# A gated cross-attention block with routed experts: twice-normalised tokens turned through DRAM and VectorE instead of TensorE

## The chip, the cores and the metric

The kernel runs on 1 core of one Trainium2 chip. The metric is the device time of one execution in microseconds; the time before is the median of three runs. The profile is one further execution, read by the hardware profiler; its own time stands in the table below.

## What is computed

A block with two residual parts over `x` (32 batches of 224 tokens with 512 channels) and a context of 750 rows per batch:

```python
x = x + tanh(g_xattn[0]) * xattn(layernorm(x), ctx_1024, ...)   # attention, (x + attended) @ Wo.T + bo
x = x + tanh(g_ffn[0])   * ffn(layernorm(x), ...)               # routed experts

# in ffn: 32 experts x 4 sets, groups of 32 consecutive tokens
logits = einsum('bntd,des->bntes', grouped, Wc) + bc + tie
perm = (logits == max(logits, over the 32 tokens of a group))
permuted = einsum('bntd,bntes->bnesd', grouped, perm)           # then W1, relu, W2, and back by perm
```

The change concerns the product `grouped @ Wc`, 224 tokens by 512 channels by 128 choices (32 experts x 4 sets) for each batch. Its operand is the token after the second layernorm, called twice-normalised here.

## The kernel before

The program has three stages, one after the other: `attention_and_routing` (about 1,296 us of the span), `experts_up` and `experts_down`. The change touches the first alone.

`attention_and_routing` first prepares products of the weights (`weights`), and then runs one step per batch, 34 in all (s = -1 to 32), most of them in a hardware loop of two steps. A step works on three batches at once: s, whose scores, softmax and value sums are made (`now`); s + 1, which is loaded, turned and multiplied by the weights (`nxt`); and t = s - 1, whose result is normalised a second time and routed (`tail`). A fourth, s + 2, has its `x` normalised and its context blocks loaded (`after`). Steps 1 to 30 have `tail`, `now` and `nxt`.

There is no scheduler: each engine runs its own list, written out by hand, and waits on semaphores. Every list is worked through strictly in its order. A product of two float32 operands is made of three passes (`three`, L827 to L829) over high and low halves. ScalarE copies a result from PSUM as the high half (names with H) and VectorE subtracts it for the low half (names with L).

On TensorE a step is: `scores(0)`, transposes of the next `xn`, `scores(1)`, `queries(0)`, the transposes of the twice-normalised tokens `xn2` (`turn_tokens`, L837, eight of them into two PSUM banks), `queries(1)`, the transposes of `probs` (L910), the first half of the direct output, the routing product (L922: `wc` with `xn2T`, four matmuls), the value sums `sums(0)` and `sums(1)`, the second half of the direct output, and the value product with `w_vo` for both token tiles, which waits for `oTL`.

VectorE, in the second half of a step, has the low halves of `probsT` (L705), the 32x32 block transposes of the context `ctx_blocks` (L718, four, one ahead of the `probsT` subtractions and three behind), `add_direct(0)` (L738), the selection of the routed tokens from the logits (L790, L793, L795), the gate shares (L801, L804), `oTL` of the first half (L730), `ctxTL` (L723, four), the statistics of the next `xn` (L175, L178), `oTL` of the second half (L730) and the normalisation of `xn` (L183).

GpSimd adds a bias to `x` (L572), makes reciprocal deviations (L188, L190) and, once the statistics of `xn` are there, the six `ctxL` subtractions (L579). These are the last readers of `ctx_raw`.

All loads and stores are issued by SP, on one hardware queue. Per step: the stores of `x` to `x2` (L507, printed as `x_scratch`), the next `ctx_raw` after the `ctxL` subtractions (L164; 125 rows of 6 x 2 KB, 1,500 KB in one DMA), the next `x` (L157), the stores of the tokens' fp16 halves (L520, `halves`), the next `xn` (L161) and four loads of context blocks (L169). Tiles of 224 tokens go as 128 and 96 rows. At the end of the stage SP loads the halves of all tokens back (`tok`, L540 and L534).

The profile prints the buffer `xn2` as `xn` where it stands on VectorE, ScalarE or TensorE (the numbers behind names are left out).

Of the kernel before, what the change touches and what calls it, by code (L numbers as in the profile page):

```python
# [13 lines left out]
P = 128  # L14
# [86 lines left out]
def attention_and_routing(nc, sh, a, scratch, carried):  # L101
# [14 lines left out]
    EARLY = (B - 1) * Q // P  # L116

    with ExitStack() as es:
# [73 lines left out]
        def weights():  # L192
            with ExitStack() as ws:
# [37 lines left out]
                with nc.Block() as block:  # L231
                    @block.sync
                    def _(sp):
# [10 lines left out]
                        sp.dma_start(wc[:, :, :], a["L0_ffn_Wc"].rearrange("(t p) e s -> p t (e s)", p=P)).then_inc(small, 16)  # L244
# [78 lines left out]
                    def _(act):  # L323
# [13 lines left out]
                        act.wait_ge(small, 16 * 7)  # L337
# [8 lines left out]
                    def _(dve):  # L346
# [11 lines left out]
                        dve.wait_ge(small, 16 * 7)  # L358
# [35 lines left out]
        xn2T = sb("xn2T", [P, DT, Q])  # L394
# [21 lines left out]
        xn2T_ready, xn2T_copied = sem("xn2T_ready"), sem("xn2T_copied")  # L416
# [14 lines left out]
        def bank(n, rows=P, cols=BANK):  # L431
# [4 lines left out]
        FILLS = ([("xnT", n, 1) for n in range(2)] + [("xn2T", n, -1) for n in range(2)] + [("pT", n, 0) for n in range(3)]  # L436
                 + [("logits", 0, -1)])
        FREED = {"xn2T": (xn2T_copied, 2), "logits": (logits_read, 1), "pT": (pT_low, 3), "xnT": (xnT_low, 2)}

        def ring(kind, n):  # L440
            at = next(f for f, (k, m, _) in enumerate(FILLS) if (k, m) == (kind, n))
            return at, 4 + at % 4
# [6 lines left out]
        def wait_ring(pe, step, kind, n):  # L449

            at, _ = ring(kind, n)
            back = 0
            while True:
                at -= 4
                if at < 0:
                    at, back = at + len(FILLS), back + 1
                k, m, off = FILLS[at]
# [39 lines left out]
        with nc.Block() as block:  # L497
            @block.sync
            def _(sp):
                def one(s, par):  # L500
# [84 lines left out]
            def _(act):  # L585
                def one(s, par):
# [82 lines left out]
            def _(dve):  # L669
                def one(s, par):  # L670
# [72 lines left out]
                    if tail:  # L743

                        dve.wait_ge(rstd2, ev(t, 1))
                        if not isinstance(s, int) or t >= 1:
                            dve.wait_ge(halves_out, 32 * t)
                            dve.wait_ge(xn2T_ready, ev(t - 1, 2, 1))
# [31 lines left out]
                    if now:  # L780
                        for n in range(3):
                            low_pair(pTL, pTH, "pT", s, 3, n, pT_high, pT_low, KP)
                    if nxt:
                        turn_ctx(range(1, DT))
                        add_direct(0)
                    if tail:
# [10 lines left out]
                    if now:  # L797

                        for q, (_, n) in enumerate(QT):
                            dve.wait_ge(probs_ready, ev(s, 2, q))  # L800
                            dve.reciprocal(share[0:n, q, 0:1], total[0:n, q:q + 1]).then_inc(recip, 1)  # L801
                        for q, (_, n) in enumerate(QT):
                            dve.wait_ge(recip, ev(s, 2, q))
                            dve.tensor_scalar(share[0:n, q, 1:2], share[0:n, q, 0:1], gate[0:n, :], None, ALU.mult).then_inc(share_ready, 1)  # L804
                        oT_lows(0)
                    if nxt:
                        ctxT_lows(range(DT))
# [15 lines left out]
            def _(pe):  # L823
# [17 lines left out]
                def one(s, par):  # L841
# [75 lines left out]
                    if tail:  # L917
                        pe.wait_ge(xn2T_copied, ev(t, 2, 1))
                        wait_ring(pe, s, "logits", 0)
                        _, bk = ring("logits", 0)  # L920
                        for d in range(DT):
                            mm = pe.matmul(bank(bk, P, Q), wc[:, d, :], xn2T[:, d, :], start=(d == 0), stop=(d == DT - 1))  # L922
                        mm.then_inc(logits_ready, 1)
                    if now:
                        pe.wait_ge(pT_low, ev(s, 3, 2))
                        pe.wait_ge(ctx_low, ev(s, KC, KC - 1))
                        sums(0)
                        sums(1)
# [663 lines left out]
def flamingo_gated(nc, a, out):  # L1592
# [3 lines left out]
        "halves": nc.dram_tensor("halves_scratch", [sh.B, sh.Q, sh.DT, 2, P], F16, kind="Internal").ap(),  # L1596
        "choices": nc.dram_tensor("choices_scratch", [P, sh.T], F16, kind="Internal").ap(),
# [30 lines left out]
```

## Time and profile before

| | us |
|---|---|
| time, median of 3 runs | 1766.67 (1766.28 to 1772.16) |
| profiled execution, its own time | 1768.54 |
| its span, first to last instruction | 1766.8 |
| TensorE busy | 1638.6 (93%) |
| VectorE busy | 1244.2 (70%) |
| ScalarE busy | 737.5 (42%) |
| GpSimd busy | 490.6 (28%) |
| mean granted TensorE clock | 0.97 of full speed |
| DMA, mean | 133 GB/s |

The span and the engines' busy times come from the page of the profile. A wait is put down to the semaphore that came last. A timeline row gives the start and the duration of instructions that follow each other, and in square brackets how long the engine had stood idle before them and for whom. For DMAs on SP, the row is the time in which SP issues them; when their data has landed is told by the rows on DMA issues, and by those who wait.

### The profile page before, as it was taken

To read this page: it belongs to the slowest core of one execution; us is meant where nothing else is said; L and a number is where in the kernel's file an instruction comes from. 1 tells how busy PE (TensorE), PEld (TensorE's weight loads), DVE (VectorE), ACT (ScalarE), POOL (GpSimd) and SP (SyncE) were. 2 spreads that over 40 slices of the span, in tenths; PEclk is the share of its full clock that TensorE was granted. 3 is DMA by queue.
4 is the path that set the end of the run, shared out by engine and by line. 5 is a ranking of instruction groups with operands and counts; after the bars stand their busy time and mean duration, and the time that the engine had idled before them with its cause. 6 is when DMAs were issued, how large, how long until landed. Compare 5 with 4: busy or idle time off the path is not lost. (4 is left out here: it accounts for less than half of the span.)

```text
span 1766.8 us, 44820 instructions
## 1 busy us (share of the span) xinstructions
PE 1638.6 (93%) x17696; PEld 1431.9 (81%) x17696; DVE 1244.2 (70%) x2043; ACT 737.5 (42%) x1335; POOL 490.6 (28%) x555
## 2 busy tenths in 40 slices
PE   8899999999999999999999999999559995698898
PEld 5798999988999989999989999889448774566565
DVE  5688777888778887778887778886324442876666
ACT  3344344443444443444443444434124342455454
POOL 1324322324323234223233223243033330211110
PEclk9999999999999999999999999999779998799999
DMA  7345454445454455444455454452973228445454
GB/s 208 91 112 141 132 140 139 118 118 141 128 143 136 111 129 139 127 143 130 111 138 132 138 141 118 117 142 75 270 186 102 73 72 165 96 141 168 128 147 138
DMA packets 288127, 235.05 MB, mean 133 GB/s; under 512 B 41296, under 2 KB 232016, under 8 KB 287888
## 3 DMA queue, kind: packets, MB, share of 16 engines
q1 hardware_dynamic: 288016, 233.38, 49.8%
q8 instruction: 94, 1.54, 0.4%
q14 instruction: 17, 0.14, 0.0%
HBM read 183.79 MB, written 49.55 MB: 132 GB/s over the span
## 5 line engine op out<-in xcount | busy, mean ns | idle before, releaser
L579 POOL TENSOR_TENSOR ctxL<-ctx_raw,ctxH 125x512 fp32r<-125x512 f32 x192 | 255.9, 1371 | 8.3 <-ACT ctxH L664 8.3
L595 ACT ACTIVATE probs<-ps,exp_shift 128x750 f32<-128x750 f32 x64 | 56.8, 888 | 416.7 <-DVE exp_shift L697 416.7
L827 PE MATMUL ps<-probsTL,ctxH 125*128 125x224 f32 x768 | 215.9, 281 | 0.3 <-DVE probsTL L705 0.3
L572 POOL TENSOR_TENSOR x<-x,out_bias_row 128x512 f32<-128x512 f32 x64 | 81.2, 1292 | 482.0 <-DMA x<-in_x 474.3
L828 PE MATMUL ps<-probsTH,ctxL 125*128 125x224 f32 x768 | 211.3, 275 | 0.0
L829 PE MATMUL ps<-probsTH,ctxH 125*128 125x224 f32 x768 | 209.6, 273 | 0.0
L827 PE MATMUL ps<-ctxTL,atH 128*96 128x376 f32 (+1 forms) x512 | 173.5, 339 | 6.3 <-DVE x L738 6.3
L828 PE MATMUL ps<-ctxTH,atL 128*96 128x376 f32 (+1 forms) x512 | 172.6, 337 | 0.0
L829 PE MATMUL ps<-ctxTH,atH 128*96 128x376 f32 (+1 forms) x512 | 172.1, 336 | 0.0
L1530 PE MATMUL ps_down<-w2T,hidden_wide 64*64 64x128 f32 x3584 | 121.0, 282 | 51.8 <-DVE w2T L1462 29.0
L1442 ACT ACTIVATE stage<-ps_down 128x512 f32<-128x512 f32 x224 | 122.2, 640 | 108.1 <-PE ps_down L1530 106.6
L1530 PEld LDWEIGHTS ps_down<-w2T,hidden_wide 64*64 64x64 f32 x3584 | 104.6, 138 | 75.6 <-issue 72.6
L1481 DVE STREAM_TRANSPOSE answers<-stage 128x4096 f32<-128x4096 f32 x28 | 127.9, 4570 | 46.0 <-ACT stage L1442 45.9
L827 PEld LDWEIGHTS ps<-probsTL,ctxH 125*128 125x128 f32 x768 | 147.5, 192 | 0.8 <-DVE probsTL L705 0.8
L828 PEld LDWEIGHTS ps<-probsTH,ctxL 125*128 125x128 f32 x768 | 147.5, 192 | 0.0
L829 PEld LDWEIGHTS ps<-probsTH,ctxH 125*128 125x128 f32 x768 | 147.5, 192 | 0.0
L1160 DVE TENSOR_SCALAR chosen<-ps_up 128x512 f32<-128x512 f32 x112 | 77.5, 692 | 99.1 <-PE ps_up L1237 99.1
L827 PE MATMUL ps<-xnTL,w_qkH 128*128 128x224 f32 x512 | 142.5, 278 | 1.4 <-DVE xnTL L705 1.4
L828 PE MATMUL ps<-xnTH,w_qkL 128*128 128x224 f32 x512 | 140.4, 274 | 0.0
L829 PE MATMUL ps<-xnTH,w_qkH 128*128 128x224 f32 x512 | 140.4, 274 | 0.0
L615 ACT ACTIVATE ctxTH<-ctx_blocks 128x750 fp32r<-128x750 f32 x128 | 106.8, 834 | 79.6 <-DVE ctx_blocks L718 75.8
L1237 PEld LDWEIGHTS ps_up<-pick,tok 128*128 128x128 f16 x3584 | 110.6, 99 | 23.8 <-issue 22.5
(143 smaller groups left out, 3978.9 us busy)
## 6 DMA issues: line engine op xcount, KB each, us to landing
ctx_blocks<-in_ctx SPq DMA_DIRECT2D x128, 375.0 KB, 6.5
ctx_raw<-in_ctx SPq DMA_DIRECT2D x32, 1500.0 KB
x_pairs<-x_scratch SPq DMA_DIRECT2D x56, 256.0 KB, 3.6
out<-x_pairs SPq DMA_DIRECT2D x56, 256.0 KB, 2.3
tok<-halves_scratch SPq DMA_DIRECT2D x4, 3456.0 KB, 27.6
xn<-in_x SPq DMA_DIRECT2D x32, 256.0 KB, 3.2
x<-in_x SPq DMA_DIRECT2D x32, 256.0 KB, 5.6
x_scratch<-x SPq DMA_DIRECT2D x32, 256.0 KB, 3.1
```

The costliest lines, as they stand in the source:

```text
L572: pool.tensor_tensor(xv, xv, out_bias_row[0:n, :], ALU.add).then_inc(bias_added, 1)
L579: pool.tensor_tensor(ctxL[:, c, :], ctx_raw[:, c, :], ctxH[:, c, :].bitcast(F32), ALU.subtract).then_inc(ctx_low, 1)
L595: act.activation(probs[0:n, q, :].rearrange("p (a b) -> p a b", b=KH), score_view(q), ACT.Exp, bias=shift[0:n, q, 1:2], scale=SCALE, accum ...
L615: act.activation(ctxTH[:, m, :].rearrange("p (n j) -> p n j", j=KJ), ctxB[:, :, m, 0:KJ], ACT.Copy).then_inc(ctxT_high, 1)
L827: pe.matmul(out, lh, rl, start=first, stop=False)
L828: pe.matmul(out, ll, rh, start=False, stop=False)
L829: return pe.matmul(out, lh, rh, start=False, stop=last)
L1160: eng.tensor_scalar(dst, src, 1.0 / UP, None, ALU.mult).then_inc(moved[1], 1)
L1237: mm = pe.matmul(out, tok[:, t, tt, h, :], rhs, start=(h == 1), stop=(h == 0))
L1442: act.activation(stage[:, q % 2, :, j0:j0 + KB, :].rearrange("p d j e -> p j d e"), ps[:, n % RING, :].rearrange("p (j d e) -> p j d e", j ...
L1481: dve.transpose(answers[:, q // 2, at, :, :].rearrange("p d n e -> p d e n"), stage[:, q % 2, :, :, :].rearrange("p d j e -> p d e j")).th ...
L1530: mm = pe.matmul(out.rearrange("p (y t e) -> p t y e", t=2, e=2), wide[par][at, g, :, :].rearrange("p e n -> p (e n)"), w2T[at, g, q * QW: ...
```

## The change

The second normalisation's result `xn2` is no longer transposed by TensorE. SP stores it to a new DRAM scratch (224 x 512 float32, 448 KB), waits until both stores have landed, and loads it back with four DMAs as `xn2B`: partition 32a + j holds token 32n + j, channels 128a to 128a + 127, for the seven groups n. One VectorE `transpose` of 128x896, in place, then turns every 32x32 block, so that partition 32a + i holds channel 128a + 32m + i of all tokens. `wc` is loaded in the order of channels that fits this, with four DMAs for one. ScalarE's copies of `xn2T` are gone, and the PSUM banks that the transposes took are given to others (`FILLS`, `ring`). On TensorE the routing product goes from ahead of `sums(0)` to between `sums(0)` and `sums(1)`; on VectorE the selection goes behind `ctxTL`. The three new semaphores are `xn2_out` (stores landed), `xn2_blocks_in` (loads landed) and `xn2_turned`.

```diff
@@ weights, SP (ScalarE and VectorE then wait for small at 16 * 10 where it was 16 * 7) @@
-                        sp.dma_start(wc[:, :, :], a["L0_ffn_Wc"].rearrange("(t p) e s -> p t (e s)", p=P)).then_inc(small, 16)
+                        for blk in range(4):
+                            wc_v = a["L0_ffn_Wc"].rearrange("(a m i) e s -> a i m (e s)", a=4, m=DT)[blk]
+                            sp.dma_start(wc[32 * blk:32 * blk + 32, :, :], wc_v).then_inc(small, 16)
...
@@ attention_and_routing @@
+    xn2B_v = scratch["xn2"].rearrange("(n j) (a c) -> a j n c", j=32, a=4)
...
-        FILLS = ([("xnT", n, 1) for n in range(2)] + [("xn2T", n, -1) for n in range(2)] + [("pT", n, 0) for n in range(3)]
-                 + [("logits", 0, -1)])
+        FILLS = [("xnT", 0, 1, 4), ("xnT", 1, 1, 5), ("pT", 0, 0, 6), ("pT", 1, 0, 7), ("pT", 2, 0, 4), ("logits", 0, -1, 5)]
...
@@ SP, behind load_x @@
                     if tail:
+                        if not isinstance(s, int) or t >= 1:
+                            sp.wait_ge(logits_ready, ev(t - 1, 1))
+                        for q, (q0, n) in enumerate(QT):
+                            sp.wait_ge(xn2_ready, ev(t, 2, q))
+                            sp.dma_start(scratch["xn2"][q0:q0 + n, :], xn2[0:n, q, :]).then_inc(xn2_out, 16)
                         for q, (q0, n) in enumerate(QT):
                             sp.wait_ge(half_low, ev(t, 2, q))
                             sp.dma_start(scratch["halves"][t, q0:q0 + n], halves[0:n, q, :, :, :]).then_inc(halves_out, 16)
+                        sp.wait_ge(xn2_out, 32 * t + 32)
+                        for blk in range(4):
+                            sp.dma_start(xn2B[32 * blk:32 * blk + 32, :, :, :].rearrange("p n m i -> p n (m i)"), xn2B_v[blk]).then_inc(xn2B_in, 16)
...
@@ ScalarE @@
-                    if tail:
-                        for h in range(2):
-                            high_pair(xn2T, "xn2T", t, 2, h, xn2T_ready, xn2T_copied)
...
@@ VectorE, behind the probsT subtractions (the selection goes from behind add_direct(0) to behind ctxT_lows) @@
+                    if tail:
+                        dve.wait_ge(xn2B_in, 64 * ev(t, 1))
+                        dve.transpose(xn2B[:, :, :, :], xn2B[:, :, :, :]).then_inc(xn2_turned, 1)
...
@@ TensorE @@
-                    if tail:
-                        pe.wait_ge(xn2_ready, ev(t, 2, 1))
-                        turn_tokens(xn2, "xn2T", s, xn2T_ready)
...
                         sums(0)
+                    if tail:
+                        pe.wait_ge(xn2_turned, ev(t, 1))
+                        wait_ring(pe, s, "logits", 0)
+                        _, bk = ring("logits", 0)
+                        for d in range(DT):
+                            mm = pe.matmul(bank(bk, P, Q).rearrange("p (n j) -> p n j", j=32), wc[:, d, :], xn2B[:, :, d, :], start=(d == 0), stop=(d == DT - 1))
+                        mm.then_inc(logits_ready, 1)
+                    if now:
                         sums(1)
```

SP's queue in step 1, from the load of the next `ctx_raw` to the next `xn`, before:

```order
L164 DMA ctx_raw<-in_ctx 125x6x512 [waits ctx_low]
L157 DMA x_76<-in_x 128x512 [waits xn2_ready,x_out0]
L157 DMA x_76<-in_x 96x512
L520 DMA halves_scratch<-token_halves 128x1024 [waits half_low]
L520 DMA halves_scratch<-token_halves 96x1024 [waits half_low]
L161 DMA xn<-in_x 128x512 [waits keydot,xnT_ready]
```

and now:

```order
L166 DMA ctx_raw<-in_ctx 125x6x512 [waits ctx_low]
L159 DMA x_76<-in_x 128x512 [waits xn2_ready,x_out0]
L159 DMA x_76<-in_x 96x512
L528 DMA xn_scratch<-xn_537 128x512 [waits xn2_ready]
L528 DMA xn_scratch<-xn_537 96x512 [waits xn2_ready]
L531 DMA halves_scratch<-token_halves 128x1024 [waits half_low]
L531 DMA halves_scratch<-token_halves 96x1024 [waits half_low]
L534 DMA xn_blocks<-xn_scratch 32x7x128 [waits xn2_out]
L534 DMA xn_blocks<-xn_scratch 32x7x128 x3
L163 DMA xn<-in_x 128x512 [waits keydot,xnT_ready]
```

The two new stores (`xn_scratch`) stand behind `ctx_raw` and `x`, and the new loads (`xn_blocks`) with their wait stand ahead of the next `xn`.

VectorE in the same step, from the `probsT` subtractions to the gate shares, before:

```order
L705 TENSOR_TENSOR probsTL<-ps,probsTH 125x448 [waits pT_high] x3
L718 STREAM_TRANSPOSE ctx_blocks<-ctx_blocks 128x25x32 [waits ctx_blocks_in]
L718 STREAM_TRANSPOSE ctx_blocks<-ctx_blocks 128x25x32 x2
L738 SCALAR_TENSOR_TENSOR x_76<-ps,gate,x_76 128x512 [waits bias_added,direct_ready]
L790 SCALAR_TENSOR_TENSOR logits<-ps,bc,tie 128x224 [waits logits_ready]
```

and now, as far as the selection:

```order
L716 TENSOR_TENSOR probsTL<-ps,probsTH 125x448 [waits pT_high] x3
L796 STREAM_TRANSPOSE xn_blocks<-xn_blocks 128x896 [waits xn2_blocks_in]
L729 STREAM_TRANSPOSE ctx_blocks<-ctx_blocks 128x25x32 [waits ctx_blocks_in]
L729 STREAM_TRANSPOSE ctx_blocks<-ctx_blocks 128x25x32 x2
L749 SCALAR_TENSOR_TENSOR x_76<-ps,gate,x_76 128x512 [waits bias_added,direct_ready]
L804 RECIPROCAL gate_over_sum<-prob_sum 128x1 [waits probs_ready]
L804 RECIPROCAL gate_over_sum<-prob_sum 96x1 [waits probs_ready]
L807 TENSOR_SCALAR gate_over_sum<-gate_over_sum,gate 128x1 [waits recip]
L807 TENSOR_SCALAR gate_over_sum<-gate_over_sum,gate 96x1 [waits recip]
L741 TENSOR_TENSOR oTL<-ps,oTH 128x448 [waits oT_high]
L734 TENSOR_TENSOR ctxTL<-ctx_blocks,ctxTH 128x750 [waits ctxT_high] x4
L815 SCALAR_TENSOR_TENSOR logits<-ps,bc,tie 128x224 [waits logits_ready]
```

The new transpose, with its wait for the four loads, stands ahead of three of the context transposes and all that follows, and the selection (from L815 on) has moved behind `ctxTL`.

## Rows read from the trace of the kernel before

**Rows 1.** The page, busy us (share of the span) and instructions of TensorE.
```profile
PE 1638.6 (93%) x17696; PEld 1431.9 (81%) x17696; DVE 1244.2 (70%) x2043; ACT 737.5 (42%) x1335; POOL 490.6 (28%) x555
```
**Rows 2.** Waits, 130 to 1260 us: who for whom, total us, times, longest.
```profile
POOL x L572 <- DMA x<-in_x: 458.7, 29, 16.9
...
PEld ps L827 <- DVE oTL L730: 15.4, 30, 1.5
```
**Rows 3.** Timeline of TensorE: start, duration, line, operation, tiles, forms, count.
```profile
677.24 0.95 PE L837 MATMUL ps<-ident,xn 128*128 128x128 f32 x8
677.97 0.35 PE L827 MATMUL ps<-xnTL,w_qkH 128*128 128x224 f32 x1
...
684.84 1.67 PE L922 MATMUL ps<-xn2T,wc 128*128 128x224 f32 x8
686.19 0.43 PE L827 MATMUL ps<-probsTL,ctxH 125*128 125x224 f32 x1
```
**Rows 4.** Timeline of VectorE in the same step.
```profile
685.21 2.77 DVE L718 STREAM_TRANSPOSE ctx_blocks<-ctx_blocks 128x800 f32<-128x800 f32 x3
...
691.20 0.63 DVE L730 TENSOR_TENSOR oTL<-ps,oTH 128x448 fp32r<-128x448 f32 x1 [0.83 <-ACT oTH L620]
...
696.33 0.41 DVE L178 BATCH_NORM_AGGREGATE mean_var<-bn_stats 128x2 f32<-128x6 f32 x2
696.66 0.59 DVE L730 TENSOR_TENSOR oTL<-ps,oTH 128x448 fp32r<-128x448 f32 x1
```
**Rows 5.** Timeline of GpSimd, 645 to 690 us.
```profile
648.01 2.53 POOL L572 TENSOR_TENSOR x<-x,out_bias_row 128x512 f32<-128x512 f32 x2 [15.96 <-DMA x<-in_x]
...
660.48 8.01 POOL L579 TENSOR_TENSOR ctxL<-ctx_raw,ctxH 125x512 fp32r<-125x512 f32 x6
...
685.54 2.54 POOL L572 TENSOR_TENSOR x<-x,out_bias_row 128x512 f32<-128x512 f32 x2 [15.89 <-DMA x<-in_x]
```
**Rows 6.** Timeline of SP's queue, issues of one step.
```profile
668.69 0.30 SPq L164 DMA_DIRECT2D ctx_raw<-in_ctx  x1
672.50 2.21 SPq L157 DMA_DIRECT2D x<-in_x  x2
675.49 1.35 SPq L520 DMA_DIRECT2D halves_scratch<-token_halves  x2
681.80 0.90 SPq L161 DMA_DIRECT2D xn<-in_x  x2
```
**Rows 7.** Windows: length, busy us by engine, clock, DMA share, GB/s.
```profile
670.00:675.00 5.00, 5.00 (x34) 4.75 (x33) 4.06 (x8) 3.65 (x6) 0.00 (x0) 1.00 0.31 112
...
679.00:682.00 3.00, 3.00 (x30) 3.00 (x29) 2.37 (x7) 2.23 (x6) 0.00 (x0) 1.00 0.33 127
```
**Rows 8.** DMA issues, whole span: count, KB each, median us to landing.
```profile
ctx_blocks<-in_ctx SPq DMA_DIRECT2D x128, 375.0 KB, 6.5
...
halves_scratch<-token_halves SPq DMA_DIRECT2D x32, 256.0 KB, 3.7
...
x_scratch<-x SPq DMA_DIRECT2D x32, 192.0 KB, 2.1
halves_scratch<-token_halves SPq DMA_DIRECT2D x32, 192.0 KB, 10.0
```
**Rows 9.** SP's queue at the end of the attention stage.
```profile
1289.35 0.94 SPq L520 DMA_DIRECT2D halves_scratch<-token_halves  x2
1294.47 1.34 SPq L534 DMA_DIRECT2D tok<-halves_scratch  x2
```
**Rows 10.** Timeline of SP's queue at the start, the last small load.
```profile
14.44 0.65 SPq L246 DMA_DIRECT2D bc<-in_L_ffn_bc  x1
```
**Rows 11.** Timeline of ScalarE at the start, after its wait for the small loads.
```profile
17.90 0.20 ACT L338 ACTIVATE gate<-g_raw 128x1 f32<-128x1 f32 x1
```
**Rows 12.** Windows in the second to last step, columns as in rows 7.
```profile
1239.00:1241.00 2.00, 0.39 (x2) 0.39 (x3) 0.48 (x3) 1.42 (x4) 0.00 (x0) 0.66 0.34 98
1241.00:1243.00 2.00, 2.00 (x11) 2.00 (x11) 0.56 (x1) 1.32 (x3) 0.00 (x0) 0.50 0.65 193
```

More of the change, by code:

```diff
@@ L336, in _ @@
                             act.activation(split["Wv"][0][:, h, :], raw["Wv"][:, h, :], ACT.Copy).then_inc(split_high, 1)
-                        act.wait_ge(small, 16 * 7)
+                        act.wait_ge(small, 16 * 10)
                         act.activation(gate[:, :], g_raw[:, :], ACT.Tanh).then_inc(gate_done, 1)
@@ L357, in _ @@
                             dve.tensor_tensor(lo[:, h, :], raw[name][:, h, :], hi[:, h, :].bitcast(F32), ALU.subtract).then_inc(split_low, 1)
-                        dve.wait_ge(small, 16 * 7)
+                        dve.wait_ge(small, 16 * 10)
                         for n, col in enumerate((2, 1)):
@@ L393, in attention_and_routing @@
         halves = sb("token_halves", [P, 2, DT, 2, P], F16)
-        xn2T = sb("xn2T", [P, DT, Q])
+        xn2B = sb("xn2_blocks", [P, Q // 32, DT, 32])
         logits = sb("logits", [P, NB, G])
@@ L432, in bank @@
             return ps[0:rows, n * BANK:n * BANK + cols]
-        FILLS = ([("xnT", n, 1) for n in range(2)] + [("xn2T", n, -1) for n in range(2)] + [("pT", n, 0) for n in range(3)]
-                 + [("logits", 0, -1)])
-        FREED = {"xn2T": (xn2T_copied, 2), "logits": (logits_read, 1), "pT": (pT_low, 3), "xnT": (xnT_low, 2)}
+        FILLS = [("xnT", 0, 1, 4), ("xnT", 1, 1, 5), ("pT", 0, 0, 6), ("pT", 1, 0, 7), ("pT", 2, 0, 4), ("logits", 0, -1, 5)]
+        FREED = {"logits": (logits_read, 1), "pT": (pT_low, 3), "xnT": (xnT_low, 2)}
         def ring(kind, n):
-            at = next(f for f, (k, m, _) in enumerate(FILLS) if (k, m) == (kind, n))
-            return at, 4 + at % 4
+            at = next(f for f, (k, m, _, _) in enumerate(FILLS) if (k, m) == (kind, n))
+            return at, FILLS[at][3]
         def exists(step, batch_off):
@@ L449, in wait_ring @@
         def wait_ring(pe, step, kind, n):
-            at, _ = ring(kind, n)
+            at, bk = ring(kind, n)
             back = 0
             while True:
-                at -= 4
+                at -= 1
                 if at < 0:
                     at, back = at + len(FILLS), back + 1
-                k, m, off = FILLS[at]
+                k, m, off, other = FILLS[at]
+                if other != bk:
+                    continue
                 if isinstance(step, int) and step - back < -1:
@@ L785, in one @@
                         add_direct(0)
+                    if now:
+                        for q, (_, n) in enumerate(QT):
+                            dve.wait_ge(probs_ready, ev(s, 2, q))
+                            dve.reciprocal(share[0:n, q, 0:1], total[0:n, q:q + 1]).then_inc(recip, 1)
+                        for q, (_, n) in enumerate(QT):
+                            dve.wait_ge(recip, ev(s, 2, q))
+                            dve.tensor_scalar(share[0:n, q, 1:2], share[0:n, q, 0:1], gate[0:n, :], None, ALU.mult).then_inc(share_ready, 1)
+                        oT_lows(0)
+                    if nxt:
+                        ctxT_lows(range(DT))
                     if tail:
@@ L796, in one @@
                                           best[:, :].unsqueeze(2).broadcast_to([P, NB, G]), ALU.is_equal).then_inc(perm_ready, 1)
[L797 to L807, printed above, removed]
                     if after:
@@ L916, in one @@
                         out_tile(0, 0, (xnTH, xnTL), (woH, woL), direct_ready)
[L917 to L923, printed above, removed]
                     if now:
@@ L927, in one @@
                         sums(0)
+                    if tail:
[5 more added lines that the diff above has]
+                        mm.then_inc(logits_ready, 1)
+                    if now:
                         sums(1)
```

5 lines of the change are left out of this document (3 added, 2 removed).

## The prediction

> **What bounds the kernel now.** I read the page's busy times first: TensorE is busy 93% of the span [rows 1]. Then the waits of the attention stage, which tell whether anything holds it: in 1,130 us TensorE's weight loads wait 15.4 us in 30 waits for `oTL`, half a microsecond a step, while GpSimd waits 458.7 us for `x` from DRAM, 29 times and up to 16.9 us [rows 2]. So a step is bound by TensorE's own work, VectorE stands right behind it, and a load needs far longer than its size suggests, hidden so far. One step takes 37.5 us (the `x` addition starts at 648.01 and at 685.54, [rows 5]), and 30 of the 34 steps have all parts, with a next batch loaded and an earlier one routed (s = 1 to 30).
>
> Next, the timelines of one such step. TensorE does the eight transposes of the twice-normalised tokens in 0.73 us (677.24 to 677.97) and the routing product in 1.35 us (684.84 to 686.19) [rows 3]. VectorE's second `oTL`, for which the value product waits, ends at 696.66 + 0.59 = 697.25 [rows 4]: with the half microsecond above, VectorE is level with TensorE there.
>
> Last, the DMA queue, as the change sends data through DRAM and back within one step. SP issues `ctx_raw` at 668.69, `x` from 672.50, the token halves from 675.49 [rows 6]; all are on one queue. After 670 the engines' mean busy share is 0.31 and, from 679 to 682, 0.33 at 127 GB/s: about 5 of 16 engines work and 11 have nothing left, though neither `x` nor the halves are complete [rows 7]. GpSimd gets `x` at 685.54 only, 16.85 us after `ctx_raw` went out [rows 5]. The second store of the halves lands 10.0 us after its issue (median); the same size of `x_scratch`, with no `ctx_raw` ahead, takes 2.1 [rows 8]. I read this as a line: `ctx_raw` (1,500 KB) sits on 5 engines, and what is issued behind it in the same queue has a share on those 5 that waits. The 3.7 us of the first halves store doesn't speak against it, as both stores count on one semaphore and the 11 free engines of both can fill the first count.
>
> The Trainium skill, "DMA: Bandwidth & Descriptors", section "Why a DMA increments its semaphore by 16 and not by 1", says that such a DMA runs on the largest divisor up to 16 of the outer dimension: 125 rows give 5 engines, 128, 96 or 32 rows give 16. The share of 0.33 agrees.
>
> **The change part by part, per full step.**
> Removed: 0.73 us of TensorE, and ScalarE's two copies of `xn2T`. ScalarE is busy 2.23 of 3 us in that stretch [rows 7] and waits for TensorE and VectorE in the rest, so that is nothing.
> Moved: the routing product goes behind the first half of the value sums, the selection (three VectorE instructions) behind the `ctxTL` subtractions. Both keep their length.
> Added on VectorE: one block transpose of 128x896. Three of 128x800 take 2.77 us [rows 4], 0.92 each; by elements 1.03 us.
> Added on SP: two stores (448 KB together), a wait until they have landed, four block loads (448 KB). They stand after `x`, and behind the wait are the next `xn` load (issued at 681.80 before, [rows 6], needed only for statistics about 14 us later) and `ctx_blocks`, later still: no cost.
>
> When do the blocks arrive? The new stores are issued from 674.7 (672.50 + 2.21), behind `ctx_raw` and `x`: exactly the halves' place in the line. The halves' second store is issued at 675.49 + 1.35 - 0.4 = 676.4 and lands 10.0 us later, at 686.4 [rows 6, 8]. So the new stores land at 686.4, and SP's wait ends there. Then four loads: three earlier issues of 0.37 us are 1.1 us, and the last needs 2.1 us at least (`x_scratch`, quiet queue) and 6.5 at most (`ctx_blocks`, the same 512-byte pieces but over three times the bytes) [rows 8]: 3.2 to 7.6 us. I take 4.2, nearer to the low row, since each load has only 112 KB, plus about 1 us for the halves, which now go between. The blocks are in at 690.6.
>
> VectorE wants them where its next instruction now is `ctx_blocks`, at 685.21 [rows 4]. It stands 5.4 us, with everything behind it on its queue: three `ctx_blocks` transposes, `oTL`, `ctxTL`, statistics of the next `xn`, and the `oTL` that the value product needs. Of the added 1.03 us, about 0.4 of the 0.83 us of idle time before the first `oTL` [rows 4] is taken back (ScalarE's copies follow the later transposes). So 5.4 + 1.0 - 0.4 = 6.0 us. Nothing absorbs this: the 0.73 us saved on TensorE end in its wait for `oTL`, beside the routing product's wait for the blocks.
>
> Does the next step recover? No, the delay closes a loop: statistics, which ended at 696.33 + 0.41 = 696.74, or 659.24 one step earlier, release GpSimd's `ctxL` (8.01 us, [rows 5]), which frees `ctx_raw` for the load at 668.69, 9.45 us later. From there 17.7 us to the landing at 686.4, 4.2 to the blocks, and 696.74 - 685.21 = 11.5 plus 1.03 less 0.4, or 12.2, back to the statistics: 9.45 + 17.7 + 4.2 + 12.2 = 43.55 us against 37.5. The step becomes this loop, and TensorE is no longer its bound.
>
> 30 steps x 6.0 = **180 us**. With the ends of the landing time, 3.2 and 7.6 us, it is 5.0 and 9.4 a step, 150 and 282 us.
>
> Step 31 loads no `ctx_raw`, so its round trip should hide. The last step: the halves' stores are issued from 1289.35 and land by 1294.47, when SP goes on [rows 9]. The new stores take that place, then 4.2 for the blocks, 1.0 for the turn, 2.7 for the product at the lower clock (twice 1.35) and about 1.3 for the selection, less 1.3 that SP still needed in before for its last two loads [rows 9]: **8 us**, 4 to 11. At the start `wc` comes in four loads and the wait for the small loads covers all; the wait was just met (the last of these is issued at 14.44, ScalarE goes on at 17.9), and three issues of about 0.65 delay it by 2 us, partly under TensorE's work: **1 us**, 0 to 2 [rows 10, 11].
>
> Sum: 1768.5 + 180 + 8 + 1 = 1957.5, against the profiled execution's own time; the median shown is 1.9 us lower, so 1956.
>
> **The rivals.**
> *The round trip is hidden after all.* For it: the first halves store's 3.7 us [rows 8], if that is a real landing. Stores issued from 674.7 (672.50 + 2.21, [rows 6]) to about 676 would land by 680, and loads at the same price, with 1.1 us of issues, by 684.8, just before 685.21. VectorE's 1.03 us less its whole 0.83 us of idle time move `oTL` by 0.2 us a step: 6 us, with 9 at the ends 1768.5 + 6 + 9 - 2 = 1782. Against it: GpSimd's 685.54. By the Trainium skill, "DMA: Bandwidth & Descriptors", section "Anatomy of one DMA — SWDGE (gpsimd) path", a transfer costs 2.0 us plus its bytes at 436 GB/s, so an estimate of 3.05 us for 448 KB and 6.1 for there and back; it would make the same 1782. The 16.85 us of `x`, with as many bytes, disagree.
> *Faster.* The blocks come in time, and VectorE's added time vanishes in idle time that the rows don't price, so that TensorE's 0.73 us count: 30 x 0.73 = 22 less, 9 more at the ends, 1768.5 - 22 + 9 - 2 = 1754. It decides if blocks land before 685.2 and `oTL` no later than TensorE, now 0.7 us earlier. TensorE already waits for `oTL` today [rows 2], which speaks against.
> *Much slower: TensorE's clock.* It would now stand 2 to 3 us twice a step, before the routing product and before the value product. At 1239 to 1241 it was busy 0.39 of 2 us, and the granted clock went to 0.66 there and to 0.50 (the 1.2 GHz level) in 1241 to 1243 [rows 12]. That loses 2 x 0.34 + 2 x 0.5 = 1.7 us of its work; if it happens in each step and delays what frees `ctx_raw`, 30 x 1.7 = 51 more: 2007. Against it: a late TensorE has slack in the loop above, which does not pass through it.
>
> **How the numbers follow.** The forecast has 0.78, with a range of its own from 1905 (landing low, some of it hidden) to 2000; the clock 0.10; the hidden trip 0.08; faster 0.04. The range that holds 8 in 10 takes in the clock rival: 1905 to 2020. The bound for "same" is 0.5%, about what a measurement of this kernel can tell from no change. The hidden trip, 0.9% above, may end within that bound: I give 0.03 of it to same. Faster 0.04, same 0.03, slower 0.93.
>
> **What would show it.** VectorE's transpose of the blocks should be preceded by about 5.4 us of idle time in each step, ended by the block loads; SP's block loads should be issued some 17.7 us after `ctx_raw`; the step should be about 43.5 us; TensorE should wait for that transpose and for `oTL`. Idle time of nothing there, with a step of 37.7, makes the hidden trip right. A granted clock well below 1 inside steps shows the third rival. The prediction is wrong if the stores don't wait behind `ctx_raw`.

## The result, and the profile after

The kernel after takes **1939.28 us** (median of 4 runs, 1936.27 to 1952.04) against 1768.7 for the kernel before on the same chip: a ratio of 1.0977 [1.0923, 1.103]. 1956 was predicted, with a range of 1905 to 2020. The profiled execution took 1936.27 us, 167.7 more than the profiled one of before.

The page's busy times of the kernel after, beside [rows 1]:

```profile
PE 1660.4 (86%) x17440; PEld 1433.0 (74%) x17440; DVE 1277.7 (66%) x2075; ACT 705.7 (36%) x1271; POOL 490.1 (25%) x555
```

TensorE has 256 instructions less (the transposes) and yet 22 us more busy time; its share of the longer span falls from 93% to 86%, so it stands far more than before.

The waits of the kernel after, 130 to 1400 us (who for whom: total us, times, longest), beside [rows 2]:

```profile
POOL x L586 <- DMA x<-in_x: 445.0, 29, 16.0
...
DVE xn_blocks L796 <- DMA xn_blocks<-xn_scratch: 140.7, 30, 6.0
PEld ps L841 <- DVE oTL L741: 89.3, 30, 3.3
...
PEld ps L937 <- DVE xn_blocks L796: 49.2, 30, 3.0
```

New is VectorE's wait for the blocks: 30 times, 140.7 / 30 = 4.69 us each. Behind it TensorE waits twice a step, for the turned blocks (1.6 us) and for `oTL` (3.0 us; 0.5 before).

SP's queue in one step of the kernel after, beside [rows 6] (start, duration, line, transfer, count):

```profile
713.36 0.29 SPq L166 DMA_DIRECT2D ctx_raw<-in_ctx  x1
718.59 1.03 SPq L159 DMA_DIRECT2D x<-in_x  x2
719.72 1.18 SPq L528 DMA_DIRECT2D xn_scratch<-xn  x2
721.58 1.34 SPq L531 DMA_DIRECT2D halves_scratch<-token_halves  x2
731.10 1.79 SPq L534 DMA_DIRECT2D xn_blocks<-xn_scratch  x4
...
756.46 0.30 SPq L166 DMA_DIRECT2D ctx_raw<-in_ctx  x1
```

The stores go out at 719.72 and have landed at 731.10, when SP goes on to the block loads: 17.74 us after `ctx_raw`. Their landing times, beside [rows 8] (KB each, median us to landing):

```profile
xn_blocks<-xn_scratch SPq DMA_DIRECT2D x128, 112.0 KB, 2.5
...
xn_scratch<-xn SPq DMA_DIRECT2D x32, 192.0 KB, 10.3
```

VectorE in the same step, beside [rows 4]:

```profile
703.50 0.41 DVE L180 BATCH_NORM_AGGREGATE mean_var<-bn_stats 128x2 f32<-128x6 f32 x2
...
711.91 0.75 DVE L691 SCALAR_TENSOR_TENSOR x<-ps,gate_over_sum,x 96x512 f32<-96x512 f32 x1 [1.31 <-PE ps L843]
...
735.05 1.11 DVE L796 STREAM_TRANSPOSE xn_blocks<-xn_blocks 128x896 f32<-128x896 f32 x1 [3.92 <-DMA xn_blocks<-xn_scratch]
736.08 2.76 DVE L729 STREAM_TRANSPOSE ctx_blocks<-ctx_blocks 128x800 f32<-128x800 f32 x3
...
740.17 0.62 DVE L741 TENSOR_TENSOR oTL<-ps,oTH 128x448 fp32r<-128x448 f32 x1 [0.26 <-ACT oTH L634]
...
746.63 0.41 DVE L180 BATCH_NORM_AGGREGATE mean_var<-bn_stats 128x2 f32<-128x6 f32 x2
746.96 0.59 DVE L741 TENSOR_TENSOR oTL<-ps,oTH 128x448 fp32r<-128x448 f32 x1
```

And TensorE behind it, beside [rows 3]:

```profile
736.21 1.78 PE L937 MATMUL ps<-xn_blocks,wc 128*128 128x224 f32 x8 [0.68 <-DVE xn_blocks L796]
...
747.60 0.50 PE L841 MATMUL ps<-w_voL,oTH 128*128 128x512 f32 x1 [2.80 <-DVE oTL L741]
```

The step follows the loop of the prediction. `mean_var` ends at 747.04, GpSimd's `ctxL` releases the next `ctx_raw` at 756.46 (9.42 later). The load before that went out at 713.36, and from there it is 17.74 to the landing, 3.95 to the turn at 735.05, and 11.99 to `mean_var` at 747.04. The sum is 43.10 us. The mean over the whole stage agrees; GpSimd's addition of `x`, all instances of that line (count; min/median/max ns; first and last start):

```profile
L586 POOL TENSOR_TENSOR x<-x,out_bias_row x58: 1262/1283/1302, 167.9 to 1376.3; 128x512 f32<-128x512 f32 x29, 96x512 f32<-96x512 f32 x29
```

Two halves a step: (1376.3 - 167.9 - 1.3) / 28 = **43.11 us** a step. In the kernel before it is 37.52 by the same reading (160.0 to 1211.8), so 5.59 a step and 168 us in 30. The rest of the stage is at its ends. SP's queue at the end, beside [rows 9]:

```profile
1464.14 1.80 SPq L534 DMA_DIRECT2D xn_blocks<-xn_scratch  x4
1465.98 1.33 SPq L548 DMA_DIRECT2D tok<-halves_scratch  x2
1474.22 3.94 SPq L1084 DMA_DIRECT2D w<-in_L_ffn_W  x4
```

In the kernel before, behind what [rows 9] show:

```profile
1296.47 2.09 SPq L1072 DMA_DIRECT2D w<-in_L_ffn_W  x4
```

From where the stores have landed to the first weights of the next stage (`w`) it was 2.0 us before (1294.47 to 1296.47) and is 10.1 now (1464.14 to 1474.22): 8.1 more. The attention stage ends 1474.22 - 1296.47 = 177.75 us later. The expert stage behind it, whose code is the same, took 470.3 us in the profile of before and 460.3 in this one; over all profiles of this study it lies between 460 and 470, so these two profiles differ by 10 us that come from there, and that the 168 us of the steps equal the whole difference of 167.7 is chance. What causes the spread is open.

### The profile page after: what moved, and what is told of

It is laid out like the page before. It is cut to its first block and busy times, and to the rows that moved or that the text cites. A ratio compares the mean times of both kernels' runs of the same rounds, so it can differ in the third digit from the quotient of the medians.

```text
span 1934.5 us, 44539 instructions
## 1 busy us (share of the span) xinstructions
PE 1660.4 (86%) x17440; PEld 1433.0 (74%) x17440; DVE 1277.7 (66%) x2075; ACT 705.7 (36%) x1271; POOL 490.1 (25%) x555
## 3 DMA queue, kind: packets, MB, share of 16 engines
q8 instruction: 94, 1.54, 0.3%
## 5 line engine op out<-in xcount | busy, mean ns | idle before, releaser
L841 PE MATMUL ps<-probsTL,ctxH 125*128 125x224 f32 x768 | 222.5, 290 | 28.9 <-DVE probsTL L716 28.9
L841 PE MATMUL ps<-w_voL,oTH 128*128 128x512 f32 (+1 forms) x256 | 113.8, 444 | 76.8 <-DVE oTL L741 76.8
L190 POOL TENSOR_SCALAR var_eps<-mean_var 128x2 f32<-128x2 f32 x64 | 12.3, 192 | 547.8 <-DVE mean_var L180 497.9
L796 DVE STREAM_TRANSPOSE xn_blocks<-xn_blocks 128x896 f32<-128x896 f32 x32 | 35.6, 1111 | 168.4 <-DMA xn_blocks<-xn_scratch 168.4
## 6 DMA issues: line engine op xcount, KB each, us to landing
tok<-halves_scratch SPq DMA_DIRECT2D x4, 3456.0 KB, 27.2
```

Of the source, the lines that this page charges most:

```text
L841: pe.matmul(out, lh, rl, start=first, stop=False)
```

## The experiments

Each kernel was compared with the kernel before on the same chip, whose medians were 1768.7 us (first row of the table), 1766.56 (the next four), 1765.97 (the four behind them) and 1770.48 (the last two). "Step" is read from GpSimd's addition of `x` as above.

| Kernel | median us | ratio to before | step us |
|---|---|---|---|
| after | 1939.28 | 1.0977 [1.0923, 1.103] | 43.11 |
| after, `ctx_raw` split | 1856.52 | 1.0497 [1.0469, 1.0525] | 40.42 |
| before, `ctx_raw` split | 1776.99 | 1.0053 [1.0034, 1.0072] | 37.82 |
| after, ScalarE's queue | 1966.43 | 1.1124 [1.1098, 1.115] | 44.3 |
| after, deferred | 1750.50 | 0.9898 [0.987, 0.9927] | 36.68 |
| after, split, addition held | 1776.28 | 1.0058 [1.004, 1.0077] | 37.75 |
| after, blocks from the input | 1767.81 | 1.001 [0.9991, 1.0029] | 37.69 |
| before, split, addition held | 1767.44 | 1.0002 [0.9986, 1.0017] | 37.55 |
| before, late selection | 1767.37 | 1.0008 [0.9991, 1.0025] | 37.52 |
| deferred, transposes back | 1782.52 | 1.0065 [1.0039, 1.009] | 37.47 |
| deferred, split, addition held | 1752.85 | 0.9904 [0.9874, 0.9934] | 36.68 |

**Is it the line behind `ctx_raw`?** The load of 125 rows is made as 112 and 13 rows, in the kernel after and, as a control, in the kernel before.

```diff
-            sp.dma_start(ctx_raw[:, :, :], ctx_v[b]).then_inc(ctx_in, 16)
+            src = ctx_v[b]
+            sp.dma_start(ctx_raw[0:112, :, :], src[0:112, :, :]).then_inc(ctx_in, 16)
+            sp.dma_start(ctx_raw[112:KP, :, :], src[112:KP, :, :]).then_inc(ctx_in, 16)
...
-                        act.wait_ge(ctx_in, 16 * ev(f, 1))
+                        act.wait_ge(ctx_in, 32 * ev(f, 1))
```

> The changed kernel, with the load of ctx_raw in two DMAs, 112 rows and 13 rows, in place of one of 125 rows; nothing else. Theory (the line): ctx_raw occupies 5 of the 16 DMA engines for about 12 us and the new stores, on the same queue, wait there. With 112 rows on 16 engines its share per engine falls from 300 KB to below 100, so x should reach GpSimd about 8 us after ctx_raw is issued instead of 16.7, the new stores should land about 8 us earlier, and VectorE's idle time before the transpose of the blocks (4.7 us a step) should go. Step 37.5 to 38.0 us instead of 43.1, time 1770 to 1800. Rival (the trip): the way to DRAM and back takes that long by itself, whatever stands ahead; then the step stays near 43 and the time at 1935 to 1945. Rival (the order): VectorE's added transpose and the moved product cost the time; then the idle time goes but the step stays above 41 and the time above 1880.

> The kernel before, with the load of ctx_raw in two DMAs of 112 and 13 rows; nothing else. The line: GpSimd's wait for x falls by about 8 us a step, but nothing that sets the step waited for it, so the time stays at 1762 to 1775. If the slow load cost the kernel before anything, it would be below 1755, and then the first experiment would not tell of the change alone.

SP's queue of the kernel after with the split:

```profile
716.49 0.34 SPq L167 DMA_DIRECT2D ctx_raw<-in_ctx  x1
...
721.24 0.85 SPq L530 DMA_DIRECT2D xn_scratch<-xn  x2
...
728.09 1.79 SPq L536 DMA_DIRECT2D xn_blocks<-xn_scratch  x4
```

The stores have landed 11.6 us after `ctx_raw` instead of 17.74, with the same bytes and the same order of issue, and VectorE's wait for the blocks, 30 times before, has left its list but for the last step. So the line is real: how long what is stored behind the 125-row load waits depends on how that load is cut. About half of the loss is gone, and no more: 1856.52 lies outside the 1770 to 1800 that this theory expected, and the step is 40.4 us, not 37.5. Something else has come in its place. The split by itself costs the kernel before 0.5% (1776.99, above the expected 1762 to 1775), too little to be it. The kernel after with the split, VectorE's dot product of `xn` with the key bias, all instances, and the same of the kernel before below it:

```profile
L785 DVE CUSTOM_DVE_ANT_0 dot_junk<-xn,key_bias_row x64: 681/1536/1774, 57.5 to 1296.2; 128x512 f16<-128x512 f32 x32, 96x512 f16<-96x512 f32 x32
```

```profile
L772 DVE CUSTOM_DVE_ANT_0 dot_junk<-xn,key_bias_row x64: 680/685/689, 51.3 to 1206.5; 128x512 f16<-128x512 f32 x32, 96x512 f16<-96x512 f32 x32
```

Its median went from 0.685 to 1.54 us. GpSimd's addition, median 1.29 us before, takes 1.73 in the same kernel; at 727.01 it starts 10.5 us after `ctx_raw` (16.85 before, [rows 5, 6]) and so falls on the two dot products at 727.85 and 728.99. In the order of the kernel before, the late `x` had kept the two apart. VectorE's `probsTL` comes late by this, and TensorE's value sums wait 68.3 us in total for it, against 26.5 in the kernel after. TensorE's windows of the kernel after with the split (columns as in rows 7; the number ahead of the last two is the granted clock):

```profile
772.00:774.00 2.00, 0.76 (x5) 0.77 (x6) 2.00 (x4) 0.40 (x1) 0.00 (x0) 0.91 0.30 114
774.00:776.00 2.00, 2.00 (x11) 2.00 (x11) 2.00 (x4) 0.89 (x2) 0.00 (x0) 0.50 0.00 0
```

TensorE stands 2.35 us for `probsTL` before 773.24, and its clock is at 0.50, the 1.2 GHz level, in the two microseconds from 774. The Trainium skill, "SBUF — State Buffer", section "SBUF: two separate sides", says that a VectorE operation with two operands in SBUF and a GpSimd operation that reads SBUF take one port pair in turns, each for its whole instruction. The trace agrees for the most part: the two additions and the two dot products take 2.54 and 1.37 us when apart, 3.91 together, and here 3.53 from the first start to the last end (727.01 to 730.54), so they run in turns but for about 0.4 us. That the port is the reason is the page's account; the runs show that the two lengthen each other and, below, what it costs.

**Is that collision all that the split still lost?** GpSimd's addition waits for the dot product as well, in both kernels with the split.

```diff
                         pool.wait_ge(x_in[1 - par], x_arrived(s + 1, 1 - par))
+                        pool.wait_ge(keydot, ev(s + 1, 2, 1))
```

> The kernel after with ctx_raw loaded as 112 and 13 rows, and GpSimd's addition of x now also waiting for VectorE's dot product (keydot) of the batch, so that the two don't run at the same time. Theory (what the split still lost against 37.5 us a step is this collision, which makes the dot product about twice as long and the weights late): a step of 37.7 to 38.2 us, the run 1775 to 1815. Rival (the order of the routing product behind its blocks costs the rest): a step of 40 to 40.5, the run 1845 to 1865.

> The kernel before with ctx_raw loaded as 112 and 13 rows, and GpSimd's addition of x also waiting for the dot product. Theory (the split alone made the kernel before 0.5% slower because the earlier addition fell beside the dot product): 1760 to 1772. Rival (the second DMA or the smaller pieces cost it): 1774 to 1780.

After: 1776.28 us and a step of 37.75. Before: 1767.44, a ratio of 1.0002, so the 0.5% that the split cost there was the collision too. Both theories hold: of the change's 9.8%, the way `ctx_raw` is loaded and one wait account for all but 0.6%. The waits of the kernel after with both, 130 to 1400 us:

```profile
POOL x L589 <- DVE query_key_bias L786: 347.5, 29, 12.0
...
DVE xn_blocks L799 <- DMA xn_blocks<-xn_scratch: 30.6, 7, 28.8
```

The addition now waits for VectorE, not for `x`, and the blocks are waited for seven times, 28.8 of the 30.6 us in the last step. TensorE's windows over the full steps tell what the collision had cost, first with the split alone, then with the addition held too:

```profile
160.00:1210.00 1050.00, 990.01 (x6333) 899.50 (x6333) 838.15 (x1480) 392.57 (x702) 332.27 (x312) 0.96 0.59 144
```

```profile
160.00:1210.00 1050.00, 1023.71 (x6779) 925.23 (x6778) 860.64 (x1583) 418.06 (x747) 343.57 (x336) 1.00 0.63 154
```

With the split alone TensorE stands 60.0 of 1,050 us, 2.3 a step, and with the addition held 26.3, 0.9 a step. The mean clock is 0.96 against 1.00, about 42 us of full speed or 1.6 a step. These 1.4 and 1.6 us, together 3.0 by an estimate from rounded clocks, are about the 2.67 us by which the steps differ.

**Does the turn itself cost anything?** The block loads are issued a step early and read rows of the input, so that they wait for no store; the stores are still made. The routing then works on rows of the input in place of the twice-normalised tokens.

```diff
-                        sp.wait_ge(xn2_out, 32 * t + 32)
-                        for blk in range(4):
-                            sp.dma_start(... xn2B[32 * blk:32 * blk + 32] ..., xn2B_v[blk]).then_inc(xn2B_in, 16)
...
+                    if now:
+                        if tail:
+                            sp.wait_ge(logits_ready, ev(t, 1))
+                        for blk in range(4):
+                            sp.dma_start(... xn2B[32 * blk:32 * blk + 32] ..., xB_v[s, blk]).then_inc(xn2B_in, 16)
```

> The kernel after, its block loads issued a step early and read from the input x instead of from the stored tokens, so that VectorE's turn and the routing product stand where they stand after the change but nothing waits for a store or a load. Part of the computation is changed: the routing uses rows of the input, not the twice-normalised ones. The stores are still made. Theory (the wait for the trip through DRAM is the price): the price of the hidden trip, 1775 to 1800, a step of 37.5 to 38.3 us. Rival (the turn and the new order themselves cost): over 1850.

1767.81 us, 1.001 [0.9991, 1.0029], a step of 37.69: below the low end of what was expected. VectorE at the same place of that kernel:

```profile
688.66 1.09 DVE L799 STREAM_TRANSPOSE xn_blocks<-xn_blocks 128x896 f32<-128x896 f32 x1
689.68 2.75 DVE L732 STREAM_TRANSPOSE ctx_blocks<-ctx_blocks 128x800 f32<-128x800 f32 x3
...
693.82 0.62 DVE L744 TENSOR_TENSOR oTL<-ps,oTH 128x448 fp32r<-128x448 f32 x1 [0.31 <-ACT oTH L637]
```

No wait before the turn, and 0.31 us left of the 0.83 of idle time ahead of `oTL`. The turn, the moved product and the moved selection, with the transposes gone, come to 0.17 us more a step; nearly the whole price of the steps is the wait for the trip.

**Would another queue do?** The stores and the block loads are issued by ScalarE, whose queue has no `ctx_raw` in it.

```diff
-                            sp.dma_start(scratch["xn2"][q0:q0 + n, :], xn2[0:n, q, :]).then_inc(xn2_out, 16)
+                            act.dma_start(scratch["xn2"][q0:q0 + n, :], xn2[0:n, q, :]).then_inc(xn2_out, 16)
...
+                        act.wait_ge(xn2_out, 32 * t + 32)
+                        for blk in range(4):
+                            act.dma_start(... xn2B[32 * blk:32 * blk + 32] ..., xn2B_v[blk]).then_inc(xn2B_in, 16)
```

> The changed kernel, with the two stores of the twice-normalised tokens and the four block loads issued by ScalarE, on its queue, instead of SP; ctx_raw stays on SP's queue in one DMA of 125 rows. The line, if it stands in SP's queue: the other queue gets its share of the 5 engines between the packets of ctx_raw, the stores land some 3 to 5 us after their issue, the blocks before VectorE wants them, and the time is 1770 to 1805 (six DMA issues lie on ScalarE, up to 3 us a step of its time). The line, if it stands in the engines whatever queue a DMA is from: the stores still land after ctx_raw, step near 43, time 1925 to 1950. The trip: 1925 to 1950 too, but with the stores landing early.

1966.43 us, worse than the change itself and above every range that was expected. ScalarE's queue, then VectorE, in one step of that kernel, and the landing times:

```profile
733.83 0.35 ACTq L643 DMA_DIRECT2D xn_scratch<-xn  x1
...
740.96 1.89 ACTq L652 DMA_DIRECT2D xn_blocks<-xn_scratch  x4
```

```profile
753.39 1.11 DVE L794 STREAM_TRANSPOSE xn_blocks<-xn_blocks 128x896 f32<-128x896 f32 x1 [6.14 <-DMA xn_blocks<-xn_scratch]
```

```profile
xn_blocks<-xn_scratch ACTq DMA_DIRECT2D x128, 112.0 KB, 6.3
...
xn_scratch<-xn ACTq DMA_DIRECT2D x32, 192.0 KB, 6.6
halves_scratch<-token_halves SPq DMA_DIRECT2D x32, 192.0 KB, 12.7
```

The stores land sooner (6.6 us median for 192 KB, 10.3 in SP's queue), but now the block loads go out while the transfers behind `ctx_raw` are still in flight (GpSimd gets `x` at 751.14), and take over 10 us from the last issue (742.85) to the turn; in SP's queue it was 2.2 (732.89 to 735.05). So neither theory came out whole: the stores do get past a part of `ctx_raw`, and the block loads then lose more than that. Another queue gives another place in the line, not a way around it. The Trainium skill, "DMA: Bandwidth & Descriptors", section "Issuing engines are not separate DMA queues", says so: transfers of all issuing engines run on the same 16 and interleave. The trace agrees: what stayed on SP's queue lands later than in the kernel after, the second store of the halves in 12.7 us against 9.6.

**Can the trip be left in place and be waited for by nobody?** The same transfers in the same order, but VectorE turns the blocks behind its second `oTL`, TensorE makes the routing product one step later, ahead of the value sums, and the selection stands at the start of the step after that.

```diff
-                    if tail:
-                        dve.wait_ge(xn2B_in, 64 * ev(t, 1))
-                        dve.transpose(xn2B[:, :, :, :], xn2B[:, :, :, :]).then_inc(xn2_turned, 1)
...
+                    if not isinstance(s, int) or s >= 3:
+                        select(s - 3)
...
                     if now:
                         oT_lows(1)
+                    if tail:
+                        dve.wait_ge(xn2B_in, 64 * ev(t, 1))
+                        dve.transpose(xn2B[:, :, :, :], xn2B[:, :, :, :]).then_inc(xn2_turned, 1)
...
+                    if not isinstance(s, int) or s >= 2:
+                        wait_ring(pe, s, "logits", 0)
+                        route(s - 2)
```

> The changed kernel with the same stores and loads on SP's queue, behind the same ctx_raw, but with their consumers a part of a step later: VectorE turns the blocks behind the second oTL of the step, where it waits 0.8 us for GpSimd anyway, the routing product stands ahead of the value sums of the next step (two batches behind), and the selection at the start of the step after that, where VectorE waits 2.35 us for the scores. Two more steps stand ahead of the loop. All theories of the wait expect it to be hidden. The line and the trip: what is left is the 0.73 us of transposes that TensorE no longer does, 30 steps of 36.7 instead of 37.5 us, 9 us more at the ends: time 1740 to 1765. The order (VectorE's added 1.03 us sets the step): 1765 to 1800.

1750.5 us, 0.9898 [0.987, 0.9927]: faster than both kernels. SP's queue still shows the line, with the block loads 17.6 us behind `ctx_raw`:

```profile
658.18 0.30 SPq L166 DMA_DIRECT2D ctx_raw<-in_ctx  x1
...
675.78 1.80 SPq L537 DMA_DIRECT2D xn_blocks<-xn_scratch  x4
```

VectorE doesn't notice it; no wait stands ahead of its turn:

```profile
648.69 0.59 DVE L744 TENSOR_TENSOR oTL<-ps,oTH 128x448 fp32r<-128x448 f32 x1
649.20 1.10 DVE L831 STREAM_TRANSPOSE xn_blocks<-xn_blocks 128x896 f32<-128x896 f32 x1
...
656.95 0.45 DVE L758 SCALAR_TENSOR_TENSOR logits<-ps,bc,tie 128x224 f32<-128x224 f32 x1
```

The step is 36.68 us, 0.84 less than before, or 25 us in 30 steps. Much of that is given back at the ends of the stage, where the last two products now stand behind the last trip: in the profiles the stage ends 8 us sooner (1288.52 against 1296.47). By the medians the run is 16 us shorter. The profiled runs differ by 13.9, and the 6 us that are not the stage's lie in the expert stage (464.4 against 470.3), within the spread told above.

**Which part of it gains?** First the moved selection alone, in the kernel before, with TensorE's transposes kept; then the deferred version with eight transposes put back on TensorE, ahead of the routing product; and the deferred version with the split and the held addition.

```diff
                     def route(u):
+                        pe.wait_ge(xn2_ready, ev(t, 2, 1))
+                        _, bk = ring("logits", 0)
+                        for d in range(DT):
+                            for q, (q0, n) in enumerate(QT):
+                                pe.transpose(bank(bk)[:, d % 2 * Q + q0:d % 2 * Q + q0 + n], xn2[0:n, q, d * P:(d + 1) * P], ident[0:n, 0:n])
```

> The kernel before with TensorE's transposes kept and only VectorE's selection moved to the start of the next step, as in the deferred version. Theory (the deferred version's gain of 1% comes from the transposes gone and from VectorE's freer place behind the product together, the moved selection alone giving little): 1760 to 1767. Rival (the moved selection is the whole gain): 1745 to 1755.

> The deferred version with eight transposes of the twice-normalised tokens put back on TensorE, just ahead of the routing product; nothing uses what they give, ScalarE copies nothing. Theory (the gain of the deferred version is TensorE's time, the transposes' 0.73 us a step, once nothing waits for the blocks): 20 to 25 us longer than the deferred version's 1750.5, so 1766 to 1776, a step of 37.3 to 37.6 us. Rival (the gain is the freer place of the product and the turn, and the transposes are hidden): 1748 to 1755.

> The deferred version with ctx_raw loaded as 112 and 13 rows and GpSimd's addition of x held behind the dot product. Theory (once the blocks are waited for by nobody, it doesn't matter when the stores land): 1746 to 1756, a step of 36.6 to 36.9 us. Rival (something else still waits behind ctx_raw): faster than 1744.

The selection alone gives nothing: 1767.37 us, at the top of what was expected, and a step of 37.52. With the transposes back, the step is 37.47, 0.79 more than 36.68 and level with the kernel before. TensorE in that kernel:

```profile
650.35 0.95 PE L942 MATMUL ps<-ident,xn 128*128 128x128 f32 x8
651.14 1.70 PE L946 MATMUL ps<-xn_blocks,wc 128*128 128x224 f32 x8
```

650.35 to 651.14 is 0.79 us: in this order, where TensorE is the bound, the transposes count in full, and they are the whole gain of the deferred version's step. The run is 1782.52, above the 1766 to 1776 that was expected; 30 x 0.79 = 24 us of the 30 between 1752.85 and it are those steps, and the other 6, outside them, weren't traced to a cause. The split adds nothing to the deferred version (1752.85, the same step): when the stores land no longer matters.

## Why the prediction came out as it did

- **The line behind `ctx_raw`.** Predicted: stores landed 17.7 us after its issue, as the halves do [rows 6, 8]. Measured: 17.74, and 10.3 us to land for the second store (10.0 taken). That the load's spread causes it was only read from shares [rows 7]; the split kernel shows that the way the load is cut decides it.
- **The blocks.** 4.2 us taken between 3.2 and 7.6; 3.95 measured. The low row (2.1) was the near one: the loads land in 2.5 us.
- **VectorE stands.** 5.4 us taken, 4.69 measured. It was the blocks' 690.6 less the 685.21 at which VectorE comes to that place in the kernel before, 26.0 us after `mean_var` (659.24). In the kernel after it comes there 27.2 us behind it (703.91 to 735.05 - 3.92 = 731.13), so it has less left to wait; the loop doesn't pass through that. Most of that is waiting for TensorE on the way: 26.1 us in 27 waits for the value products (L691; 1.31 in the step shown), against 6.5 us in three waits before.
- **The turn.** 1.03 us less 0.4 taken back was the sum's term. It takes 1.11 us, and 0.57 of the idle time goes (0.83 to 0.26). With nothing to wait for, the reordered step costs 0.17 us, not 0.6; whether TensorE's 0.73 us, put at nothing, make up the difference is open.
- **The loop.** 9.45 + 17.7 + 4.2 + 12.2 = 43.55 was predicted, 9.42 + 17.74 + 3.95 + 11.99 = 43.10 came. The two terms that were sized too long are the blocks (0.25) and VectorE's stretch (0.21). The steps follow the loop and TensorE isn't in it, as argued.
- **The ends.** 8 us at the end taken, 8.1 measured. At the start 1 taken; what is left of 177.75 after 167.8 and 8.1 is 1.8.
- **The sum.** 1957.5 is 21 us above the profiled 1936.27. The steps were taken as 30 x 6.0 = 180 and came to 167.8, 12 less; the ends came to 1 more. The other 10 us are the expert stage, which the sum left as it was and which was that much shorter in this profile; no step of the argument is about it. The median lies 3.0 above the profile where the sum took off 1.9, which by itself brings the miss to 17.
- **The clock rival** had its premise right and failed by its condition, that a late TensorE delays what frees `ctx_raw`. The clock does fall behind many of TensorE's gaps. Windows of the kernel after, one step (the clock is the number ahead of the last two) and all full steps, and below them the full steps of the kernel before:

```profile
702.00:704.00 2.00, 0.00 (x0) 0.00 (x0) 1.93 (x6) 0.58 (x2) 0.00 (x0) 1.00 0.62 177
...
706.00:708.00 2.00, 2.00 (x6) 1.61 (x5) 2.00 (x2) 0.00 (x0) 2.00 (x3) 0.50 1.14 210
...
160.00:1210.00 1050.00, 929.53 (x5948) 830.05 (x5947) 752.32 (x1387) 365.27 (x659) 296.75 (x290) 0.98 0.49 136
```

```profile
160.00:1210.00 1050.00, 1048.99 (x7050) 954.85 (x7049) 837.58 (x1567) 447.95 (x812) 344.35 (x336) 1.00 0.49 131
```

  The mean falls from 1.00 to 0.98, about 20 us of full speed in 1,050, but the step is no longer for it: it is even shorter than the loop was forecast. What TensorE loses there ends in VectorE's shorter wait for the blocks. In the split kernel, where no wait for blocks is left to take it up, the same fall is about 1.6 of the 40.4 us.
- **The hidden-trip rival** was priced at 1782; with the trip truly hidden it is 1767.81. It had 6 us for the steps (0.17 x 30 = 5 measured) and 9 for the ends; that kernel has no trip at the end. The estimate of 6.1 us beside it takes a figure that the Trainium skill, "DMA: Bandwidth & Descriptors", section "Anatomy of one DMA — SWDGE (gpsimd) path", states for DMAs that GpSimd issues. SP issues those here, and the second store alone took 10.3 us.
- **The faster rival** asked for blocks in time and a VectorE that isn't later. The deferred version gives both, at 1750.5 where 1754 was worked out. In the order that the change has, it didn't come even with the blocks always in time (1767.81).
- **What the prediction didn't see:** `x`'s late arrival, 458.7 us of harmless waiting in [rows 2], kept GpSimd's addition off VectorE's dot product. A trip that is merely quicker meets that next, as the split kernel did: it is 90 us slower than before, and the held addition takes out 80 of them.

## What to carry to other kernels

Where these runs are a guide, price a round trip through DRAM by the landing time of a transfer that already stands at that place in the queue (10 us here), not by its bytes (2.1 us on a quiet queue), and find out which large load it stands behind. If an in-order engine must wait for it, the wait closes a loop with whatever releases that load, so add the loop up rather than the wait alone. Letting the consumer stand a step later gained here (1750.5 us); hurrying the transfer came back near the kernel before only once a second wait was placed (1776.28). When a wait is taken away, look at what it had kept apart.

## What the runs showed of the hardware

- A 1,500 KB load of 125 rows delays the stores behind it to 17.7 us after its issue; as 112 and 13 rows, to 11.6 us. From another issuing engine the stores landed sooner (192 KB in 6.6 us in place of 10.3, medians), the loads later (6.3 in place of 2.5), and the run was longer.
- GpSimd's addition and VectorE's dot product, each of two operands in SBUF, lengthen each other: 1.29 to 1.73 us and 0.685 to 1.54 us (medians).
- That collision, 1.2 us on VectorE in the step read (0.99 + 1.55 in place of 1.37), cost 2.67 us a step (40.42 against 37.75): TensorE stood longer, by 1.4 us in the mean, and in many steps its clock then fell to the lower level for about two.
